# Mixture-of-experts layer: the high and low parts of the tokens stream through the first layer side by side

## The diff under test

The high and low parts of a token block are streamed as one matmul of 256 columns against the high part of the weights; the low part of the weights takes the high part of the tokens alone, in 128 columns. That makes 8 + 8 matmuls per tile in place of 24. The sum of the high-token and low-token results, which PSUM accumulated before, is now made by other engines: ScalarE copies the second half out of PSUM to SBUF, and VectorE adds the first half. A tile's first-layer result takes two PSUM banks in place of one. TensorE's order in a step becomes: transposes of tile j+3, first layer of tile j+2, second layer of tile j.

```diff
@@ -162,6 +162,7 @@
         xg = hold_v[:, 0:1024].bitcast(BF16).rearrange("p (r n) -> p r n", r=XRING)
         xgT = hold_q[:, 512:1024].bitcast(BF16).rearrange("p (r n) -> p r n", r=2)
         ysb = hold_q[:, 1024:1536].rearrange("p (r n) -> p r n", r=2)
+        hs = hold_q[:, 3072:4096].rearrange("p (r n) -> p r n", r=2)
         hf = hw[:, 0:2048].bitcast(F32).rearrange("p (r n) -> p r n", r=2)
         hhi = hw[:, 0:2048].rearrange("p (r n two) -> p r n two", r=2, two=2)[:, :, :, 1]
         hlo = hw[:, 2048:3072].rearrange("p (r n) -> p r n", r=2)
@@ -256,7 +257,7 @@
             sem("cnt_rdy"), sem("plan"), sem("row_rdy"), sem("slot_in"), sem("slotT_in"), sem("slotT"),
             sem("gidx_rdy"), sem("ei_rdy"))
         xg_in = [sem(f"xg_in{r}") for r in range(XRING)]
-        xgT_rdy, xgT_cp, h_rdy, h_act, h_lo, y_rdy, y_cp = (sem("xgT_rdy"), sem("xgT_cp"), sem("h_rdy"), sem("h_act"),
+        xgT_rdy, xgT_cp, h_rdy, h_second, h_sum, h_act, h_lo, y_rdy, y_cp = (sem("xgT_rdy"), sem("xgT_cp"), sem("h_rdy"), sem("h_second"), sem("h_sum"), sem("h_act"),
                                                             sem("h_lo"), sem("y_rdy"), sem("y_cp"))
         y_out = [sem("y_out0"), sem("y_out1")]
         yg_in = [sem(f"yg_in{b}") for b in range(B)]
@@ -279,6 +280,10 @@
         def matrix(turn, n):
 
             return w1_views(2 * turn + n, n) if n < 2 else w2_views(turn, n)
+
+        def hpart(k):
+
+            return ps[:, 2 + 2 * k:4 + 2 * k, :].rearrange("p b (f r n) -> p (b f) r n", r=2, n=P)
 
         A_CHUNKS = W_SLOTS * TURNS
         assert A_CHUNKS == E + E // 2
@@ -624,27 +629,45 @@
 
             def expert_tile(j, k, free):
 
-                act.wait_ge(h_rdy, j + 1)
+                act.wait_ge(h_sum, j + 1)
                 if free:
                     act.wait_ge(y_rdy, j - 1)
-                act.activation(hf[:, k, :], ps[:, 2 + k, :], ACT.Silu).then_inc(h_act, 1)
+                act.activation(hf[:, k, :], hs[:, k, :], ACT.Silu).then_inc(h_act, 1)
 
             def result(j, k, free):
                 act.wait_ge(y_rdy, j + 1)
                 if free:
                     act.wait_ge(y_out[k], 8 * (j - k))
-                act.copy(ysb[:, k, :], ps[:, 4 + k, 0:H]).then_inc(y_cp, 1)
-
+                act.copy(ysb[:, k, :], ps[:, 6 + k, 0:H]).then_inc(y_cp, 1)
+
+            def second_part(j, k, free):
+
+                act.wait_ge(h_rdy, j + 1)
+                if free:
+                    act.wait_ge(h_act, j - 1)
+                act.copy(hs[:, k, :].rearrange("p (f n) -> p f n", n=P), hpart(k)[:, :, 1, :]).then_inc(h_second, 1)
+
+            second_part(0, 0, False)
+            second_part(1, 1, False)
             expert_tile(0, 0, False)
+            second_part(2, 0, True)
             expert_tile(1, 1, False)
             result(0, 0, False)
+            second_part(3, 1, True)
             expert_tile(2, 0, True)
             result(1, 1, False)
-            with act.Fori(1, MOE_TILES // 2) as jj:
+            with act.Fori(1, MOE_TILES // 2 - 1) as jj:
+                second_part(2 * jj + 2, 0, True)
                 expert_tile(2 * jj + 1, 1, True)
                 result(2 * jj, 0, True)
+                second_part(2 * jj + 3, 1, True)
                 expert_tile(2 * jj + 2, 0, True)
                 result(2 * jj + 1, 1, True)
+            second_part(MOE_TILES - 1, 0, True)
+            expert_tile(MOE_TILES - 2, 1, True)
+            result(MOE_TILES - 3, 0, True)
+            expert_tile(MOE_TILES - 1, 0, True)
+            result(MOE_TILES - 2, 1, True)
             result(MOE_TILES - 1, 0, True)
 
             def scale_first(b):
@@ -877,19 +900,35 @@
                     dve.wait_ge(h_rdy, j - 1)
                 dve.tensor_copy(xgT[:, k, :], ps[:, k, 0:256].bitcast(BF16)).then_inc(xgT_cp, 1)
 
+            def parts(j, k):
+                dve.wait_ge(h_second, j + 1)
+                hk = hs[:, k, :].rearrange("p (f n) -> p f n", n=P)
+                dve.tensor_tensor(hk, hpart(k)[:, :, 0, :], hk, ALU.add).then_inc(h_sum, 1)
+
             def hidden(j, k):
                 dve.wait_ge(h_act, j + 1)
                 dve.tensor_tensor(hlo[:, k, :], hf[:, k, :], hhi[:, k, :], ALU.subtract).then_inc(h_lo, 1)
 
             tokens(0, 0, False)
             tokens(1, 1, False)
+            parts(0, 0)
+            tokens(2, 0, True)
+            parts(1, 1)
             hidden(0, 0)
-            tokens(2, 0, True)
-            with dve.Fori(0, MOE_TILES // 2 - 1) as jj:
+            tokens(3, 1, True)
+            with dve.Fori(0, MOE_TILES // 2 - 2) as jj:
+                parts(2 * jj + 2, 0)
                 hidden(2 * jj + 1, 1)
-                tokens(2 * jj + 3, 1, True)
+                tokens(2 * jj + 4, 0, True)
+                parts(2 * jj + 3, 1)
                 hidden(2 * jj + 2, 0)
-                tokens(2 * jj + 4, 0, True)
+                tokens(2 * jj + 5, 1, True)
+            parts(MOE_TILES - 3, 0)
+            hidden(MOE_TILES - 4, 1)
+            tokens(MOE_TILES - 1, 0, True)
+            parts(MOE_TILES - 2, 1)
+            hidden(MOE_TILES - 3, 0)
+            parts(MOE_TILES - 1, 0)
             hidden(MOE_TILES - 2, 1)
             hidden(MOE_TILES - 1, 0)
 
@@ -1128,15 +1167,19 @@
             def through_w1(j, k, e, free):
                 pe.wait_ge(xgT_cp, j + 1)
                 if free:
-                    pe.wait_ge(h_act, j - 1)
-                terms = [(a, r, c) for c in range(KC) for a, r in ((0, 0), (0, 1), (1, 0))]
+                    pe.wait_ge(h_sum, j - 1)
+                both = xgT[:, k, :].rearrange("p (r c n) -> p r c n", r=2, c=KC)
                 for f in range(FC):
-                    for n, (a, r, c) in enumerate(terms):
-                        o = (2 * c + a) * F + f * P
-                        ins = pe.matmul(ps[:, 2 + k, f * P:(f + 1) * P],
-                                        w1[:, bass.ds(e, 1), o:o + P].rearrange("p o n -> p (o n)"),
-                                        xgT[:, k, (r * KC + c) * P:(r * KC + c + 1) * P],
-                                        start=(n == 0), stop=(n == len(terms) - 1))
+                    dst = hpart(k)[:, f, :, :]
+                    for c in range(KC):
+                        for a in (0, 1):
+                            o = (2 * c + a) * F + f * P
+                            weight = w1[:, bass.ds(e, 1), o:o + P].rearrange("p o n -> p (o n)")
+                            if a == 0:
+                                pe.matmul(dst, weight, both[:, :, c, :], start=(c == 0), stop=False, skip_group_check=True)
+                            else:
+                                ins = pe.matmul(dst[:, 0, :], weight, both[:, 0, c, :], start=False, stop=(c == KC - 1),
+                                                skip_group_check=True)
                 ins.then_inc(h_rdy, 1)
 
             def through_w2(j, k, e, free):
@@ -1146,41 +1189,43 @@
                 terms = [(c, h, r) for c in range(FC) for h, r in ((hhi, 0), (hhi, 1), (hlo, 0))]
                 for n, (c, h, r) in enumerate(terms):
                     o = (2 * c + r) * H
-                    ins = pe.matmul(ps[:, 4 + k, 0:H], h[:, k, c * P:(c + 1) * P],
+                    ins = pe.matmul(ps[:, 6 + k, 0:H], h[:, k, c * P:(c + 1) * P],
                                     w2[:, bass.ds(e, 1), o:o + H].rearrange("p o n -> p (o n)"),
                                     start=(n == 0), stop=(n == len(terms) - 1))
                 ins.then_inc(y_rdy, 1)
 
-            def tile_step(j, k, slot, e0, e1):
+            def tile_step(j, k, slot, e0, e2):
 
                 known = isinstance(j, int)
+                if not (known and j + 3 >= MOE_TILES):
+                    turn_tokens(j + 3, 1 - k, (slot + 3) % XRING, True)
                 if not (known and j + 2 >= MOE_TILES):
-                    turn_tokens(j + 2, k, (slot + 2) % XRING, True)
-                if not (known and j + 1 >= MOE_TILES):
-                    through_w1(j + 1, 1 - k, e1, not (known and j < 1))
+                    through_w1(j + 2, k, e2, True)
                 through_w2(j, k, e0, not (known and j < 2))
 
 
-            number = [pe.alloc_register(f"expert{n}") for n in range(STEPS + 1)]
+            number = [pe.alloc_register(f"expert{n}") for n in range(STEPS + 2)]
 
             def experts(j, count):
                 pe.load(number[:count], ei[0:1, bass.ds(j + 2, count)])
                 return [pe.snap(reg, min_val=0, max_val=E - 1) for reg in number[:count]]
 
-            e = experts(0, 3)
+            e = experts(0, 4)
             turn_tokens(0, 0, 0, False)
             turn_tokens(1, 1, 1, False)
             through_w1(0, 0, e[0], False)
-            tile_step(0, 0, 0, e[0], e[1])
-            tile_step(1, 1, 1, e[1], e[2])
+            turn_tokens(2, 0, 2, True)
+            through_w1(1, 1, e[1], False)
+            tile_step(0, 0, 0, e[0], e[2])
+            tile_step(1, 1, 1, e[1], e[3])
```

(6 more changed lines are left out.)

## The computation

```python
B, S, D = hidden.shape              # 4, 512, 256
x = hidden.reshape(-1, D)
logits = x @ router_w
top_vals, top_ids = jax.lax.top_k(logits, TOP_K)      # TOP_K = 2
probs = jax.nn.softmax(top_vals, axis=-1)
combine = jnp.zeros((T, NUM_EXPERTS), dtype=x.dtype)
combine = combine.at[jnp.arange(T)[:, None], top_ids].add(probs)
out = jnp.zeros_like(x)
for e in range(NUM_EXPERTS):
    h = jax.nn.silu(x @ W1[e]) @ W2[e]                # W1[e]: 256x512, W2[e]: 512x256
    out = out + combine[:, e:e + 1] * h
```

## Baseline

| | before |
|---|---|
| median of 3 executions | 560.35 us |
| the profiled execution's own time | 563.2 us |
| its span in the profile | 561.3 us |
| TensorE busy, matmuls | 423.9 us (76%) |
| VectorE busy | 273.9 us (49%) |
| ScalarE busy | 218.8 us (39%) |
| GpSimd busy | 252.8 us (45%) |
| first-layer matmuls on the chain that ended last | 15% of the span |
| second-layer matmuls on that chain | 12% of the span |

### Its profile

How to read it: one execution, slowest core, us unless ns; L and a number is a source line. 1 busy time by engine, 2 the same in 40 slices (tenths; PEclk the granted TensorE clock), 3 DMA queues, 4 the chain that set the end, 5 groups by cost and what they waited for, 6 DMA issues and landing times. The chain is left out here.

```text
span 561.3 us, 10808 instructions
## 1 busy us (share of the span) xinstructions
PE 423.9 (76%) x3583; PEld 281.4 (50%) x3587; DVE 273.9 (49%) x630; ACT 218.8 (39%) x368; POOL 252.8 (45%) x303
## 2 busy tenths in 40 slices
PE   3997799999899999976775310799989989999200
PEld 1662444444344444433664210788878878878200
DVE  2636555556675555613988781233323333333194
ACT  3540355556665555672331320122222322222245
POOL 2000244444655444461376764555545545542150
PEclk9996577779997777888856555799999999999755
DMA  8797124344443433224164200322212222221544
GB/s 292 256 307 212 38 77 115 80 130 107 138 122 95 122 86 107 68 82 134 60 149 108 80 1 2 85 74 74 80 58 75 80 69 75 75 74 41 165 162 149
DMA packets 47722, 60.39 MB, mean 108 GB/s; under 512 B 6138, under 2 KB 37258, under 8 KB 47690
## 3 DMA queue, kind: packets, MB, share of 16 engines
q1 hardware_dynamic: 42122, 47.58, 29.3%
q0 software_dynamic: 5568, 12.37, 7.5%
HBM read 40.80 MB, written 18.90 MB: 106 GB/s over the span
## 5 line engine op out<-in xcount | busy, mean ns | idle before, releaser
L707 DVE TENSOR_REDUCE m<-ps 128x1 f32<-128x512 f32 (+3 forms) x176 | 103.7, 635 | 67.7 <-PE ps L984 67.4
L1136 PE MATMUL ps<-hold_q,w 128*128 128x128 bf16 x1128 | 91.0, 225 | 0.1
L580 ACT ACTIVATE w<-ps 128x1024 f32<-128x1024 f32 (+1 forms) x64 | 58.9, 922 | 59.9 <-PE ps L1002 59.9
L460 POOL TENSOR_SCALAR_AFFINE_SELECT w<-w 128x256 f32<-128x256 f32 x64 | 26.1, 408 | 124.6 <-ACT w L580 124.4
L1136 PEld LDWEIGHTS ps<-hold_q,w 128*128 x1128 | 76.5, 99 | 10.6 <-issue 0.4
L882 DVE TENSOR_TENSOR wqkv<-wqkv 128x512 bf16<-128x512 f32 x47 | 32.6, 694 | 92.8 <-ACT wqkv L630 92.8
L981 PE MATMUL ps<-w,hold_q 66*128 66x512 bf16 (+3 forms) x256 | 71.1, 351 | 7.1 <-DMA hold_q<-maskb 4.1
L510 POOL DMA_INDIRECT hold_v<-x_scr,gidx x47 | 45.1, 961 | 61.6 <-PE ps L1124 56.8
L1149 PE MATMUL ps<-w,wqkv 128*128 x564 | 69.5, 272 | 0.4
L630 ACT ACTIVATE wqkv<-ps 128x512 f32<-128x512 f32 x47 | 28.1, 598 | 106.3 <-PE ps L1136 106.3
L1002 PE MATMUL ps<-hold_q,w 68*128 68x512 bf16 (+3 forms) x256 | 61.2, 354 | 4.6 <-DMA hold_q<-mrow 3.7
(11 more groups left out here) (144 smaller groups left out, 512.8 us busy)
## 6 DMA issues: line engine op xcount, KB each, us to landing
hold_w<-W_dram SPq DMA_DIRECT2D x32, 512.0 KB, 4.9
q_scr<-w SPq DMA_DIRECT2D x16, 256.0 KB, 3.1
k_scr<-w SPq DMA_DIRECT2D x16, 256.0 KB, 3.3
hold_q<-q_scr SPq DMA_DIRECT2D x16, 256.0 KB, 3.8
w<-k_scr SPq DMA_DIRECT2D x16, 256.0 KB, 4.5
w<-y_scr SPq DMA_DIRECT2D x4, 1024.0 KB, 9.0
ax<-xT_dram SPq DMA_DIRECT2D x4, 512.0 KB, 7.5
x_scr<-hold_q SPq DMA_DIRECT2D x4, 512.0 KB, 4.8
```

Of the source, the lines that this page charges most:

```text
L580: act.activation(dst, src, ACT.Exp, scale=1.0 / HD ** 0.5).then_inc(exp_done, 1)
L707: dve.tensor_reduce(m8[:, g % 2, heads[0]:heads[-1] + 1, i], bank, X, ALU.max).then_inc(bank_free, 1)
L1136: ins = pe.matmul(ps[:, 2 + k, f * P:(f + 1) * P], w1[:, bass.ds(e, 1), o:o + P].rearrange("p o n -> p (o n)"), xgT[:, k, (r * KC + c) * P ...
```

## On the chip

Slower: a run takes 0.68% more time than it did.

The changed kernel takes 563.07 us (median of 12 executions) against 560.35 us (median of 12) before. The ratio is 1.0068, with a 95% interval of 1.0042 to 1.0094: slower by 0.7%, where 549.2 us had been forecast. Ratios are taken over fast executions alone, and in the rounds of the experiments single executions of the kernel before were as short as 551.25 us, so that most of its usual ones at 560 us were left out as slow: a ratio there can lie about 1% above the ratio of the medians, and for small differences the lengths of stages in the traces say more.

What follows compares the result with a forecast made beforehand. The prediction took TensorE to bound the expert stage: 560.35 us before, less 12.2 us saved over 47 tiles, plus 1.0 us for filling and end, gives 549.2 us, range 545.5 to 555.

Steps and rivals of the forecast that it cites:

- That step: Expert stage: TensorE, busy 19.96 of 20 us, sets the time, so its saving per tile is saved at the end.
- the missing 12 us: Expert stage: a tile falls by 0.26 us to about 3.13 us, 12.2 us over 47 tiles.
- The term that was mis-sized: First layer: eight matmuls at 0.078 us and eight at 0.123 make 1.60 us in place of 1.86.
- a cost of its own for each matmul: First layer: the same columns in 16 matmuls, not 24, take less time, 1.60 us in place of 1.86.
- the longer filling: Start of the expert stage: 0.5 us charged for filling with a second look-ahead tile.
- the end: Last tile: its chain of about 2.7 us is covered only by two second-layer tiles, 2.97 us; 0.5 us charged.
- The additions to ScalarE and VectorE: Each tile: a copy and an addition, like Silu (0.60 us) and subtraction (0.69); engines reach 1.59 and 1.79 us, under 3.13.
- The rival that the prediction named: Each tile: in-order ScalarE and VectorE queues make TensorE wait about 0.35 us, 16 us in all, 565 us; no separate chance.

## Afterwards

### Why the prediction was wrong

**What set the step.** The prediction said that TensorE is busy 19.96 of 20 us at full clock and that what its matmuls save per tile is saved at the end. That step failed: TensorE was the right engine, but its array was not what set the time. The expert's weights are picked by a number in a register, and TensorE's sequencer works out each distinct weight address with a register operation, one every 0.124 us. A tile has 16 of them in the first layer and 8 in the second (there 0.113 us apart), before the change and after it: over the 47 tiles the first layer had 752 in both traces. With the few other instructions of the sequencer they fill the tile's step, which was 3.39 us before and 3.41 us after. This is the main cause of the missing 12 us, and it is shown from both sides. With eight more register operations per tile and the same 24 matmuls the step became 4.42 us and the kernel took 613.68 us against 559.98 us. With none in the first layer (its expert held constant) the step was 2.88 us with 24 matmuls and 2.85 us with 16, and the kernels took 530.72 and 531.90 us.

**The term that was mis-sized.** The saving was worked out as 8 matmuls of 128 columns less at 1.86/24 = 0.078 us and 8 wider ones at 1.48/12 = 0.123 us, 0.26 us per tile. 0.078 us is no price of a matmul. In the tile that it was read from, the first twelve matmuls start 0.056 us apart, and of the rest three come in every 0.248 us, the time of two register operations; 0.078 us is the average. 0.123 us counts the whole record of the last matmul (0.27 us) as well; from start to start the second layer takes 1.31 us, 0.109 us for each. At 0.056 and 0.109 us the first layer would be 24 x 0.056 = 1.34 us or 8 x 0.109 + 8 x 0.056 = 1.32 us, just what the two kernels with constant addresses measured. So the change had next to nothing to win, 0.02 us per tile in place of 0.26: it streams the same 3072 columns and needs the same 16 addresses, and fewer instructions for them bring nothing where neither gets less.

The Trainium skill, "TensorE: Matmul & The Clock Gate", section "Wait — 56ns, not 53.3ns?", has a fixed 2.5 ns or so per warm matmul besides N / 2.4 GHz, 55.6 ns at 128 columns. The traces agree: 0.056 us, and by that page's rule 8 matmuls less would be worth an estimated 0.02 us per tile, as measured between 1.34 and 1.32 us.

**What the trace before could have told.** In the kernel before, 24 x 128 columns took 1.85 us and 12 x 256, the same 3072 columns, took 1.31 us from start to start. Equal columns at an equal clock in unequal time leave two readings: a cost of its own for each matmul, as the prediction took it, or a slower stretch that the array does not limit. The same trace decides between them. Near the start of the expert stage, at full granted clock, 24 matmuls of the same kind took 361.57 - 360.24 = 1.33 us; there the sequencer had started on their addresses 0.98 us before the first of them, against 0.39 us in a steady tile (the one whose first layer starts at 443.21 us):

```profile
360.24 1.50 PE L1136 MATMUL ps<-hold_q,w 128*128 128x128 bf16 x24
...
361.57 1.47 PE L1149 MATMUL ps<-w,wqkv 128*128 x12
```

**Where the other 3.5 us come from.** The kernel is not only unimproved but 0.7% slower (1.0042 to 1.0094), and its expert stage is 174.2 us, not 170.7. The prediction charged 0.5 us for the longer filling and 0.5 us for the end. Measured, the filling is 3.7 us longer: the first second-layer matmul comes 10.3 us after the first transpose, against 6.6 us. Two parts of that are isolated. With TensorE's new order alone (24 matmuls, nothing added elsewhere) it comes after 8.6 us, and the stage is 172.8 us: 2.1 us for working one tile further ahead, the loads of one more register included. With the Silu table loaded early in the changed kernel it comes after 9.0 us, and the stage is 173.0 us: 1.2 us for the table load. Together they make 3.3 of the 3.5 us. Before, ScalarE had loaded the table at 327.2 us, 29 us before its first Silu, while it waited for the first tile; in the changed kernel a copy that needs no table is first in its queue, and the load comes behind it, with the second layer waiting. The changed kernel's waits and timeline at the start of the stage (L648 is the new copy, L635 the Silu, L910 the subtraction, L1192 the second layer):

```profile
PE ps L1192 <- DVE wqkv L910: 1.9, 1, 1.9
```

```profile
355.30 0.59 ACT L648 COPY hold_q<-ps 128x512 f32<-128x512 f32 x1 [1.83 <-PE ps L1181]
...
355.90 1.28 ACT L635 ACT_TABLE_LOAD   x1
...
357.19 0.63 ACT L635 ACTIVATE wqkv<-hold_q 128x512 f32<-128x512 f32 x1
357.86 0.69 DVE L910 TENSOR_TENSOR wqkv<-wqkv 128x512 bf16<-128x512 f32 x1 [1.25 <-ACT wqkv L635]
...
358.68 1.63 PE L1192 MATMUL ps<-w,wqkv 128*128 x12 [1.88 <-DVE wqkv L910]
```

The load takes 1.28 us. The Trainium skill, "ScalarE activation tables: per-element evaluation and per-set limits", section "What a function is on this engine", puts two functions in different sets one table load of 1283 ns apart, and the trace agrees. Each of these stage lengths comes from one trace, and no timing shows the 1.2 us.

**What was right.** The additions to ScalarE and VectorE cost nothing in the steady steps: the new copy takes 0.59 us and the addition 0.69 us, as the prediction had taken them from the Silu and the subtraction, and both engines idle over half of the 20 us looked at. The 0.5 us charged for the end is near the wait of 0.54 us found there. The rival that the prediction named, a wait for hidden values in every tile, did not come about, and that its 565 us lie near the measured 563.07 us is chance: in the kernel's 47 tiles TensorE waited for them twice, 1.88 us at the start and 0.54 us before the second layer of the last tile but one:

```profile
520.09 2.79 PE L1192 MATMUL ps<-w,wqkv 128*128 x24 [0.54 <-DVE wqkv L910]
```

**What stays open.** Why the tile worked ahead costs 2 us that do not come back. Step by step in the traces, the last two starts of the second layer come 1.4 us earlier in the changed kernel than before, but the four steps (one in twelve) in which TensorE loads its next register numbers cost 1.1 us more together, and the first step 0.5 us more. At the loop's three entries the load of 14 registers takes 1.34 to 1.37 us, that of 13 before took 1.13 to 1.28 us, 0.46 us in all, which explains less than half of the 1.1. No run isolated the rest. TensorE's clock is not the reason: it is granted at half in the trace before and after alike when the stage begins (0.50 from 340 to 350 us), and where the changed kernel's trace alone falls from 2.4 to 1.2 GHz for a while (0.91 from 450 to 470 us, 1.00 before), the three steps from there take 12.67 us, against 12.66 us for the same three steps at full clock with the new order alone.

### What to carry to other kernels

Before pricing a matmul by length divided by count, look at the starts one by one, and at other stretches of equal columns at the same clock. If the same matmuls came faster elsewhere, if the pace changes within a stretch, or if narrow and wide matmuls come at one pace, the array is not the limit, however full TensorE's busy share. Where addresses come from registers, count the sequencer's register operations before and after a change; a change that merges matmuls which already share an address removes none of them. And when a new step is put first in an engine's queue, see what the old first step had been hiding, such as a table load.

### What the runs showed of the hardware that was not expected

- A register operation for a weight address occupies TensorE's sequencer for 0.124 us from one to the next in the first layer (0.113 us for the plainer kind in the second layer), although the profile gives it a length of 46 ns. That is more than a matmul of 256 columns takes on the array at full clock (0.109 us).
- The sequencer gets ahead where the array is the limit, and the array then runs at column pace for a while. In the second layer eight register operations take 0.90 us and the twelve matmuls 1.31 us; after it, in the changed kernel, the first six or so matmuls of the first layer come at 0.11 and 0.05 us, the rest at 0.12. An average over the tile hides both.
- The profile's busy time of TensorE was 20.00 of 20 us in a stretch in which a step took 3.41 us and the array needed 2.85 us of it (the step with constant addresses).
